# Chunk 0's first norm on ScalarE and GpSimd, and another order of the last stage, in a fused linear-attention and channel-mix kernel

**Profile.** How to read it: one execution, slowest core, us unless ns; L and a number is a source line. 1 busy time by engine, 2 the same in 40 slices (tenths; PEclk the granted TensorE clock), 3 DMA queues, 4 the chain that set the end, 5 groups by cost and what they waited for, 6 DMA issues and landing times.

```text
span 278.3 us, 7645 instructions
## 1 busy us (share of the span) xinstructions
PE 260.0 (93%) x2997; PEld 193.9 (70%) x2997; DVE 232.6 (84%) x558; ACT 162.9 (59%) x330; POOL 141.8 (51%) x161
## 2 busy tenths in 40 slices
PE   7898989957999999999999999999999999997993
PEld 7857557635887588758886688758875777683873
DVE  6588578995999989998999989996999859997393
ACT  1476784656556866487747964586348721262670
POOL 2637493558563658335843686355533514045440
PEclk9999999995899999999999999999999999999998
DMA  6910220000200022000500020001000020000213
GB/s 170 275 53 1 78 79 4 2 0 2 75 4 2 0 68 88 1 4 2 151 2 2 2 77 2 0 5 53 27 0 4 2 78 0 2 0 1 75 38 117
DMA packets 12180, 10.75 MB, mean 39 GB/s; under 512 B 2288, under 2 KB 12144, under 8 KB 12144
## 3 DMA queue, kind: packets, MB, share of 16 engines
q1 hardware_dynamic: 11392, 9.97, 11.5%
q10 hardware_dynamic: 752, 0.30, 0.4%
HBM read 6.07 MB, written 4.19 MB: 37 GB/s over the span
## 4 chain that ended last, share of the span: by engine, by line
PE 71%; DVE 11%; ACT 8%; issue 7%; POOL 2%; DVEq 0%; POOLq 0%; ACTq 0%
PE ps_x L497 10%; PE ps_x L512 7%; PE ps_x L519 6%; PE ps_z L468 5%; PE ps_x L401 5%; PE ps_y L484 5%; PE ps_y L489 5%; PE ps_x L550 4%; PE ps_z L512 4%; PE ps_x L505 3%; DVE xk L1140 3%; PE ps_z L519 3%; PE ps_x L394 2%; PE ps_x L414 2%; PE ps_x L554 2%
## 5 line engine op out<-in xcount | busy, mean ns | idle before, releaser
L1078 DVE TENSOR_TENSOR probs<-ps_z,causal 128x1024 f32<-128x1024 f32 x32 | 38.7, 1209 | 3.5 <-PE ps_z L468 3.2
L271 POOL TENSOR_TENSOR xb_tok<-x_in,beta_bc 128x1024 f32<-128x1024 f32 x8 | 19.1, 2382 | 22.0 <-DVE x_tok L1124 22.0
L497 PE MATMUL ps_x<-wo_sb,oT 128*128 128x256 f32 x128 | 29.9, 383 | 0.0
L294 POOL TENSOR_TENSOR out_tok<-tanh_r,x_tok 128x512 f32<-128x512 f32 x14 | 18.3, 1314 | 20.9 <-DVE tanh_r L1153 20.6
L279 POOL TENSOR_TENSOR prod<-qf,ksum 128x1024 f32<-128x1024 f32 x7 | 16.6, 2366 | 23.2 <-DVE ksum L1051 23.2
L264 POOL TENSOR_TENSOR abo_tok<-a_tok,bo_bc 128x1024 f32<-128x1024 f32 x8 | 19.1, 2386 | 15.8 <-issue 6.0
L497 PEld LDWEIGHTS ps_x<-wo_sb,oT 128*128 128x128 f32 x128 | 23.6, 190 | 3.8 <-issue 0.9
L226 POOL TENSOR_TENSOR rstd<-rstd,neg_half 128x4 f32<-128x4 f32 x24 | 24.9, 1039 | 1.9
L468 PE MATMUL ps_z<-qf,kfT 32*128 32x128 f32 x512 | 23.8, 301 | 1.3 <-DVE probs L1078 0.7
L484 PE MATMUL ps_y<-qf,state 32*32 32x128 f32 x512 | 21.3, 283 | 3.5 <-DVE oT L1092 3.0
L484 PEld LDWEIGHTS ps_y<-qf,state 32*32 32x32 f32 x512 | 12.4, 107 | 15.8 <-issue 11.2
(11 more groups left out here) (173 smaller groups left out, 670.6 us busy)
## 6 DMA issues: line engine op xcount, KB each, us to landing
x_in<-in_L_attn_x_dram SPq DMA_DIRECT2D x8, 512.0 KB, 4.6
out_dram<-out_tok SPq DMA_DIRECT2D x16, 256.0 KB, 2.1
xr<-in_L_attn_Wq_dram ACTq DMA_DIRECT2D x1, 256.0 KB, 4.1
xk<-in_L_ffn_W_r_dram SPq DMA_DIRECT2D x1, 256.0 KB, 5.2
xk<-in_L_ffn_W_k_dram SPq DMA_DIRECT2D x1, 256.0 KB, 5.4
xr<-in_L_ffn_W_v_dram SPq DMA_DIRECT2D x1, 256.0 KB, 6.4
wo_sb<-in_L_attn_Wo_dram SPq DMA_DIRECT2D x4, 64.0 KB, 4.3
bo_bc<-in_L_attn_bo_dram SPq DMA_DIRECT2D x1, 128.0 KB, 5.2
```

Of the source, the lines that this page charges most:

```text
L271: PL.tensor_tensor(xb_tok[n % 2][:], x_in[n % XBUF][:], beta_bc[:].unsqueeze(1).to_broadcast([P, NB, D]), ALU.add).then_inc(s_xb, 1)
L294: PL.tensor_tensor(out_tok[:, 2 * i:2 * i + 2, :], tanh_r[:, i].rearrange("p (b d) -> p b d", b=2), x2_tok[m % 3][:, 2 * i:2 * i + 2, :], ...
L497: last = mm(bk_[:, (b % 2) * D:(b % 2 + 1) * D], oT[m % 2][:, a, b, :], wo_sb[:, a, :], start=(a == 0), stop=(a == 1))
L1078: V.tensor_tensor(probs[b % 2][:].rearrange("p g (r s) -> p g r s", s=HALF), ps_z[:, :, 0:2 * P].rearrange("p g (r s) -> p g r s", s=HALF) ...
```

**Timings so far.**

| | before |
|---|---|
| median of three | 279.63 us |
| profiled execution: its own time | 280.02 us |
| profiled execution: span | 278.3 us |
| granted TensorE clock, mean | 0.979 |
| TensorE busy | 260.0 us, 93% |
| VectorE busy | 232.6 us, 84% |
| ScalarE busy | 162.9 us, 59% |
| GpSimd busy | 141.8 us, 51% |
| chain that ended last | TensorE 71%, VectorE 11%, ScalarE 8%, issue 7%, GpSimd 2% |

**Reference program.**

```python
def reference(x, ...):
    # a = layernorm(x); k and v go through Wc @ We; feat(t) = elu(t) + 1
    qf, kf = feat(q), feat(k)
    kv_cum  = cumsum(outer(kf, v), axis=tokens)
    o       = (qf * kv_cum).sum(f) / ((qf * cumsum(kf)).sum(f) + 1e-6)
    y       = a + o @ Wo + bo
    x2      = x + layernorm(y) * gamma + beta            # "first norm" is layernorm(y)
    z       = layernorm(x2)                              # "second norm"
    z_prev  = z shifted by one token
    r = sigmoid((mu_r * z + (1 - mu_r) * z_prev) @ W_r)
    k = square(relu((mu_k * z + (1 - mu_k) * z_prev) @ W_k))
    return x2 + r * (k @ W_v)
```

**Modification.** Chunk 0's first norm: ScalarE normalises all four rows of y (not two), GpSimd multiplies each by gamma and adds the residual, one row behind the other, and VectorE does none of it; VectorE's statistics of x2 are split into rows 0, 1 before the second query block and rows 2, 3 after it. The last stage: TensorE opens with the projection of chunk 6's first half, spreads the reciprocals into the four `ps_z` banks after the first mask (one copy, not four), and transposes z(5) earlier; ScalarE normalises z(6) between the two tanh of chunk 5; VectorE has another order of masks, divisions and residuals, and its gates of chunk 5 stand behind the token shifts of chunk 6; the last product with W_v is written batch by batch into four banks, each gated and added as it ends. Left out below are the declarations, the waits of the store and calls that only lose an argument.

```diff

-            def scale_residual(rows):
-                for b in rows:
-                    pool.wait_ge(s_n1, b + 1)
-                    PL.tensor_tensor(y_tok[:, b, :], y_tok[:, b, :], gamma_bc[:], ALU.mult).then_inc(s_yg, 1)
-                for b in rows:
-                    pool.wait_ge(s_yg, b + 1)
-                    PL.tensor_tensor(x2_tok[0][:, b, :], y_tok[:, b, :], xb_tok[0][:, b, :], ALU.add).then_inc(s_xg, 1)
+            def scale_residual(m):
+                for b in range(NB + 1):
+                    if b < NB:
+                        pool.wait_ge(s_n1, b + 1)
+                        PL.tensor_tensor(y_tok[:, b, :], y_tok[:, b, :], gamma_bc[:], ALU.mult).then_inc(s_t, 1)
+                    if b:
+                        pool.wait_ge(s_t, b)
+                        PL.tensor_tensor(x2_tok[m % 3][:, b - 1, :], y_tok[:, b - 1, :], xb_tok[m % 2][:, b - 1, :],
+                                         ALU.add).then_inc(s_x2, 1)

...
                         pe.wait_ge(s_pr, 8 * c)
-                elif b == 1 and c < LAST:
+                elif b == 1:
                     pe.wait_ge(s_rb, c + 1)
...
                 last.then_inc(s_v_ps, 1)
+
+            def mix_v_by_batch(m, banks):
+                pe.wait_ge(s_kah, ka_value(m))
+                pe.wait_ge(s_zT, 2 * m + 2)
+                for b, bk_ in enumerate(banks):
+                    for k in range(KD):
+                        for part in range(2):
+                            mm(bk_[:, 0:D], ka_p[0][:, k, b * P:(b + 1) * P], wv_p[part][:, k, :], start=(k == 0 and part == 0), stop=False)
+                    if b == 0:
+                        pe.wait_ge(s_kal, ka_value(m))
+                    for k in range(KD):
+                        last = mm(bk_[:, 0:D], ka_p[1][:, k, b * P:(b + 1) * P], wv_p[0][:, k, :], start=False, stop=(k == KD - 1))
+                    last.then_inc(s_vl, 1)

...
                 m, f = c - 1, c - 2
-                pe.wait_ge(s_gt, 2 * f - 1)
-                pe.wait_ge(s_oT, 4 * c)
+                pe.wait_ge(s_den, c + 1)
+                out_projection(m, 0, x0)
+                pe.wait_ge(s_pr, 8 * c + 2)
+                spread_reciprocals(c, (z0, z1, z2, z3))
+                outputs(c, 0)
+                scores(c, 1)
                 pe.wait_ge(s_gt, 2 * f)
-                spread_reciprocals(c, (ps_y, x2, x0, x1))
-                pe.wait_ge(s_pr, 8 * c + 2)
-                scores(c, 1)
-                pe.wait_ge(s_rb, c + 1)
-                outputs(c, 0)
-                pe.wait_ge(s_rb, c + 2)
-                out_projection(m, 0, x2)
+                transpose_z(f, x1, x2)
+                outputs(c, 1)
                 scores(c, 2)
-                pe.wait_ge(s_rb, c + 4)
-                transpose_z(f, x0, x1)
-                outputs(c, 1)
-                scores(c, 3)
-                pe.wait_ge(s_zT, 2 * f + 1)
+                pe.wait_ge(s_y, 2 * m + 1)
                 out_projection(m, 1, x0)
                 outputs(c, 2)
-                pe.wait_ge(s_y, 2 * m + 1)
+                scores(c, 3)
+                pe.wait_ge(s_zT, 2 * f + 2)
                 out_projection(c, 0, x2)
...
                 pe.wait_ge(s_gt, 2 * m + 1)
-                mix_v_parts(c, 0, x1)
                 pe.wait_ge(s_gt, 2 * m + 2)
-                mix_v_parts(c, 1, ps_y)
+                mix_v_by_batch(c, (x1, ps_y, x0, x2))

...

-            def normalise_y(rows):
-                act.wait_ge(s_nb1, 2)
-                for b in rows:
+            def normalise_y(m):
+                act.wait_ge(s_nb1, 2 * m + 2)
+                for b in range(NB):
                     AC.activation(y_tok[:, b, :], y_tok[:, b, :], ACT.Identity, bias=nbias1[:, b:b + 1],
...
                 m, f = c - 1, c - 2
-                act.wait_ge(s_rb_ps, c + 1)
-                act.wait_ge(s_oT, 4 * c - 4)
-                for b, bk_ in ((0, ps_y), (1, x2), (2, x0), (3, x1)):
-                    copy(rden_bc[c % 2][:, b].rearrange("p a t -> p (a t)"), bk_[:, 0:2 * P]).then_inc(s_rb, 1)
-                shift_z(f, x0, x1)
+                reciprocals(c)
+                shift_z(f, x1, x2)
                 channel_k(f, 0, z0)
                 channel_k(f, 1, z1)
                 gate_r(f, 0, z2)
+                normalise_z(m)
                 gate_r(f, 1, z3)
-                normalise_z(m)
                 shift_z(m, x0, x2)
...

-            def centre(m, rows=range(NB)):
+            def centre(m):
                 dve.wait_ge(s_st1, 8 * m + 8)
-                for b in rows:
+                for b in range(NB):
                     V.scalar_tensor_tensor(out=y_tok[:, b, :], in0=y_tok[:, b, :], scalar=mv1[:, b, 0:1], in1=gamma_bc[:],
-                                           op0=ALU.subtract, op1=ALU.mult).then_inc(s_t, NB // len(rows))
-
-            def second_residual(m, rows=range(NB)):
+                                           op0=ALU.subtract, op1=ALU.mult).then_inc(s_t, 1)
+
+            def second_residual(m):
                 dve.wait_ge(s_rs1, 2 * m + 2)
                 dve.wait_ge(s_xb, m + 1)
                 if m >= 3:
                     dve.wait_ge(s_out, 2 * m - 4)
                     dve.wait_ge(s_z, 4 * m - 8)
-                for i, b in enumerate(rows):
-                    dve.wait_ge(s_t, 4 * m + (i + 1) * (NB // len(rows)))
+                for b in range(NB):
+                    dve.wait_ge(s_t, 4 * m + b + 1)
                     V.scalar_tensor_tensor(out=x2_tok[m % 3][:, b, :], in0=y_tok[:, b, :], scalar=rstd1[:, b:b + 1],
-                                           in1=xb_tok[m % 2][:, b, :], op0=ALU.mult, op1=ALU.add).then_inc(s_x2, NB // len(rows))
-
-            def second_stats(m):
+                                           in1=xb_tok[m % 2][:, b, :], op0=ALU.mult, op1=ALU.add).then_inc(s_x2, 1)
+
+            def second_stats(m, rows=range(NB)):
                 if m >= 1:
                     dve.wait_ge(s_nb2, 2 * m)
-                else:
-                    dve.wait_ge(s_xg, 2)
-                dve.wait_ge(s_x2, 4 * m + 4)
-                row_stats(x2_tok[m % 3], stats2, s_st2, 8 * m, range(NB))
-                row_means(stats2, mv2, s_st2, 8 * m)
+                dve.wait_ge(s_x2, 4 * m + rows[-1] + 1)
+                row_stats(x2_tok[m % 3], stats2, s_st2, 8 * m, rows)
+                if rows[-1] == NB - 1:
+                    row_means(stats2, mv2, s_st2, 8 * m)

...
                 mask(c, 2)
-                if m >= 0:
-                    centre(m, (2, 3))
-                    second_residual(m, (2, 3))
                 queries(n, 0, x0)
                 if m >= 0:
-                    second_stats(m)
+                    second_stats(m, (0, 1))
                 queries(n, 1, x1)
+                if m >= 0:
+                    second_stats(m, (2, 3))
                 divide(c, 1)
...
                 mask(c, 0)
+                add_residual(m, 0, x0)
+                divide(c, 0)
                 mask(c, 1)
-                divide(c, 0)
+                divide(c, 1)
                 mask(c, 2)
-                add_residual(m, 0, x2)
-                divide(c, 1)
-                mask(c, 3)
                 add_residual(m, 1, x0)
                 divide(c, 2)
+                mask(c, 3)
                 token_shift(f, 0, *for_k)
...
                 centre(c)
-                gate(f, 0, x1)
                 second_residual(c)
-                gate(f, 1, ps_y)
                 token_shift(m, 0, *for_k)
                 token_shift(m, 1, *for_k)
                 second_stats(c)
                 token_shift(m, 0, *for_r)
                 token_shift(m, 1, *for_r)
+                gate(f, 0, x1)
+                gate(f, 1, ps_y)
                 token_difference(c)
...
                 low_part(c, 1)
-                for i, bk_ in ((0, x1), (1, ps_y)):
-                    gate(c, i, bk_)
+                for b in range(NB):
+                    i, cols = b // 2, slice((b % 2) * D, (b % 2 + 1) * D)
+                    dve.wait_ge(s_th, 2 * c + i + 1)
+                    dve.wait_ge(s_vl, b + 1)
+                    V.scalar_tensor_tensor(out=tanh_r[:, i, cols], in0=tanh_r[:, i, cols], scalar=1.0,
+                                           in1=(x1, ps_y, x0, x2)[b][:, 0:D], op0=ALU.add, op1=ALU.mult).then_inc(s_gl, 1)
                     dve.wait_ge(out_stored[i], 16 * c)
-                    dve.wait_ge(s_gt, 2 * c + i + 1)
-                    V.tensor_tensor(out_tok[:, 2 * i:2 * i + 2, :], tanh_r[:, i].rearrange("p (b d) -> p b d", b=2),
-                                    x2_tok[c % 3][:, 2 * i:2 * i + 2, :], ALU.add).then_inc(s_last, 1)
+                    dve.wait_ge(s_gl, b + 1)
+                    V.tensor_tensor(out_tok[:, b, :], tanh_r[:, i, cols], x2_tok[c % 3][:, b, :], ALU.add).then_inc(s_last, 1)

```

(11 more changed lines are left out.)

**After the run.** New time over old: 0.990, so faster.

The kernel after the change takes 276.68 us (median of four, 276.49 to 277.24), beside 279.44 us for the kernel before in the same session: ratio 0.990, 95% interval 0.988 to 0.992. It is faster by 2.8 us. The profiled executions differ a little more, 276.82 against 280.02 us.

What follows compares the result with a forecast made beforehand. TensorE was taken to bound the kernel: 279.6 us less 3.0, less 0.6 to 4.4, gives 276.0 with the clock's fall and 272.2 without. Weighted towards the fall, the forecast was 275.4 us, range 272.0 to 277.8.

Steps and rivals of the forecast that it cites:

- two main terms: Savings forecast from 279.6 us: 0.6 to 4.4 us at chunk 0's first norm, 3.0 us for last stage and tail.
- if the clock falls again, a microsecond later and for as long, about 0.6 us is left; if it holds, 3.6 to 4.4 us: Chunk 0's first norm: gain depends on TensorE's clock, 0.6 us if it falls, 3.6 to 4.4 otherwise; fall held slightly likelier.
- The waits: After chunk 0's first norm: TensorE pauses again between about 59.6 and 63.8 us, with one batch of outputs between.
- Last stage: 2.8 us: Last stage: reordered work on TensorE, ScalarE and VectorE wins about 2.8 us in all.
- The opening: Start of last stage: a projection fills TensorE's wait before the reciprocals' spread, about 1.5 us by its first channel mix.
- most of TensorE's 1.95 us before chunk 6's first channel mix would go: Last stage, before the matmuls at 252.91 us: with gates behind token shifts, most of TensorE's 1.95 us wait goes.
- The tail: 0.2 us from the last v by batch: End of kernel: last v by batch starts VectorE earlier but doubles its instructions, worth about 0.2 us.
- The way to slower, 280.6 us: Half clock hits chunk 2's dense work, a microsecond worse; the reciprocals' large copy eats the opening's gain; slower's chance 0.05.

**Why the prediction was right in its direction and range, and wrong in its terms.**

The prediction gave 275.4 us (272.0 to 277.8) for a kernel that measured 276.68 us after 279.44 us. Its two main terms were off in opposite directions. The 4.2 us that it takes off are 1.2 us for chunk 0's norm, weighted between 0.6 and 4.4 us, and 3.0 us for the last stage with the tail. In the traces chunk 0's norm gave 3.03 us and the last stage with the tail 1.10 us. That the two errors nearly cancel is luck; the start-up, 0.93 us late, is the rest.

**Main cause.** The gain comes from chunk 0's first norm. With that part alone the kernel took 276.56 us for 280.02 us of the kernel before, timed beside it; with the last stage's part alone it took 280.37 us. In the trace chunk 0's part is worth 3.03 us, and two more runs split it. With idle multiplications of an identity, whose products nobody reads, in TensorE's pauses, its clock stays at 2.4 GHz there, and the stretch from the scores of `step(1)` to those of chunk 7 takes 171.18 us in the kernel before and 169.28 us after the change: 1.90 us are VectorE's shorter way, without its two rows and the residual additions of 2.97 us. Without the idle multiplications the same stretch takes 173.05 and 170.02 us, so the low clock costs 1.87 us before and 0.74 us after: 1.13 us are clock. Other executions of the same code differ by up to 0.3 us in this stretch (172.77 us with the old norm, 169.72 us with the new one), so the split is good to about that. The times of single executions point the same way: of 27 executions of the kernel before that were timed beside these runs, six had a mean granted clock of 0.987 or 0.988 and a median of 279.15 us, the other 21 had 0.970 to 0.979 and a median of 280.13 us. So the kernel before does not always pay the full price of its low clock; where an execution saves it, no trace shows.

**Chunk 0: "if the clock falls again, a microsecond later and for as long, about 0.6 us is left; if it holds, 3.6 to 4.4 us".** This step failed. The waits were foreseen: TensorE paused between 60.4 and 64.7 us with one batch of outputs between, as forecast once the 0.93 us that this execution is late is taken off. The clock did fall, at 64.7 for 61.7 us, which is about 2 us later than before with the same 0.93 us taken off, but it stayed low for 3.3 us and not for 10.2; with chunk 0's part alone it was 3.4 us, with the last stage's part alone 10.2 us again. That the new pause would be as costly as the old one was assumed from its length, and no row bore that out. With the clock kept up by idle multiplications the new kernel won 3.77 us on the kernel before (169.28 for 173.05 us), at the low end of the 3.6 to 4.4 us forecast for that case, since chunk 2's step then waits for VectorE's mask (0.45 us in the kernel after, 0.69 us in either kernel with its pauses filled).

**Last stage: 2.8 us.** It gained 1.25 us in the trace. The opening, up to chunk 5's first channel mix, gave 0.91 us where 1.5 us was forecast. The forecast that most of TensorE's 1.95 us before chunk 6's first channel mix would go was wrong: 2.11 us stayed. Counted from chunk 7's first scores, TensorE came to this wait 1.40 us earlier than before (27.93 for 29.33 us), but the mix began only 1.24 us earlier (30.04 for 31.28 us), because VectorE gained no more than TensorE: chunk 7's centring and residual stand in front of the token shift, the residual now meets GpSimd's token difference and takes 2.45 us where four such rows take 1.66 us, and the two shifts behind it take 2.19 us for 1.75 us before. The Trainium skill (SBUF — State Buffer, Who interferes with whom) says that a VectorE instruction with two inputs in SBUF contends with a GpSimd instruction that reads SBUF; the trace agrees, 2.45 us beside GpSimd and 1.66 us when the difference is moved to VectorE. With it moved there the wait fell to 1.33 us, but 0.55 us came back in two later waits and the stage was no shorter (41.61 for 41.59 us), so the contention is real and VectorE's amount of work is the bound.

**Why even 1.25 us of the last stage is hardly seen in the time.** The clock can fall at two more places. In the start-up the kernel after is at 0.76 and 0.82 over 8 to 16 us and 0.93 us late, and that is what hides most of the 1.25 us in its own trace. Three idle multiplications more in the start-up went with a full clock there and 275.81 us, but so did two runs of the new kernel with the start-up as it is (275.50 and 275.90 us, each with another small edit later on), so this fall comes and goes with the execution and the idle multiplications are not shown to prevent it. The other place is the last stage, whose wait of 2.1 us can itself bring the clock down. It did not in the trace of the kernel after; with the last stage's part alone the next eight multiplications took 5.37 us for 3.67, and the stage took 43.02 us for 41.59, a loss of 1.43 us that is more than the stage had gained. The prediction had neither. The Trainium skill (TensorE: Matmul & The Clock Gate, What's actually happening) says that the monitor's window runs freely and is not reset when a kernel starts. The runs fit that, without proving it: four executions of one kernel had mean clocks of 0.984 to 0.994 and times of 276.64 to 275.21 us. Why all four timed executions of the kernel after had a mean clock of 0.984 or 0.985, as the one with the start-up's fall, in a start-up that both kernels share, was not shown.

**The tail: 0.2 us from the last v by batch.** It lost 0.15 us in this trace, 11.36 for 11.21 us. VectorE started earlier but has eight instructions of 0.42 us instead of four of 0.69 us, and one of them waited 0.35 us for the store of the chunk before to land. In the four other traces with the same tail that wait does not occur and the tail takes 11.11 to 11.13 us, so its usual worth is a gain of 0.1 us.

**The way to slower, 280.6 us.** It did not come in this form: the one large copy of the reciprocals held nothing up (TensorE had no wait in the last stage before 249.57 us). The nearest thing was the last stage alone at 280.37 us, for another reason.

**What to carry to other kernels.**

Price a pause of TensorE twice, by its length and by the multiplications behind it that may run at half clock; then give the second price as a spread between executions, not as a repeat of what one trace showed. Idle multiplications, whose product nobody reads, into a free bank are a cheap test of which of the two is paid: here they showed 1.87 us of clock in the kernel before and, with both kernels filled, 1.90 us of true waiting between them. They change where TensorE arrives later on, so read such a test from the stretch that it changes: the time of the whole kernel fell by only 0.9 us, as the clock fell elsewhere. When work is moved off the engine that sets a place, look at what is still in its queue there; a wait whose releaser is a busy VectorE does not shrink because the other engines come sooner.

**What the runs showed of the hardware.**

Unexpected was that one and the same pause sometimes brings the clock down and sometimes not: behind the wait of 1.95 to 2.11 us in the last stage it fell in four of the eight traces (granted clock 0.57 to 0.60 over a stretch of 4 us there) and did not in three others (the eighth had it cut to 1.33 us and kept its clock). One fall costs 1.43 us where dense work follows. Behind chunk 0 the low stretch was 10.2 us long in the two traces with the old norm and no idle multiplications, where TensorE has three waits of 1.88, about 1.5 and 1.05 us close together, and 3.3 to 3.5 us in the four with the new norm, no idle multiplications there and waits of 1.09 and 1.93 us. The single executions without a trace differ too: by their mean clocks of 0.988 and 0.978, some of the kernel before were at 1.2 GHz for about 5 us less than others, an estimate from a span of 278 us.
